# Own fetch steps at 56 and 60 of each 64, x normalised in pieces of 7 tiles, column numbers read from PSUM, attention in 26 batches of 32 with ScalarE weighting all heads

## The chip, the cores and the metric

One NeuronCore of a Trainium2 chip. The time is that of one execution on the device, in microseconds; the median of three runs is compared. The profile is of one further execution.

## The reference, cut to what matters

x is 6250 nodes of 256 numbers, with 106250 edges (src, dst), sorted by dst. Everything is float32.

```python
h = relu(layernorm(x))
hw = einsum(h, W)                                    # 4 heads of 64
e = leaky_relu(s1[:, src] + s2[:, dst], 0.2)         # s1, s2: hw times the two halves of a
alpha = softmax of e over the edges with one src     # edge_index_t = (src, dst), rows = src
x = x + relu(segment_sum(alpha * hw[:, dst], src))
h = relu(layernorm(x))
for k in range(5):
    agg = segment_sum(h[src] * norm, dst)
    h = h @ W0[k].T + agg @ W1[k].T
out = x + h
```

Each undirected edge is in the list both ways, so sums over one end can be taken over the sorted other end.

## The kernel before, in words

The edges are cut into 832 steps (STEPS) of 128 edges. For each step POOL gathers 128 rows of a table in HBM with one indirect DMA, DVE compares the step's node numbers (loc) with the column numbers 0 to 255 (iota_free) and so makes a onehot matrix, PE multiplies onehot and rows into a bank of PSUM, and DVE adds the bank into the sums at the step's first node tile. Four PSUM banks and onehots are in turn; onehots are made two steps ahead (AHEAD). A body is 16 steps (BODY) of 4 groups of 4 (GROUP). The order on each engine is the order of the code; the engines meet in counting semaphores only.

Input stage. SP loads w_att, a_att, x in two parts and the edge lists. DVE prepares the steps (L612 to L623), the masks of the softmax (L625 to L629), the score columns of the weights (L637, L638) and the statistics of x's 49 tiles (L583), then the layernorm (L589 to L601). PE turns the step numbers (L958 to L963), DVE copies them out (L659 to L668). Then for each of 49 tiles ACT normalises (L462), PE turns (L974), DVE copies (L683), PE projects (L985), DVE saves (L677) and SP sends to att_table (L342). POOL waits for all of it (L414 to L416).

Attention. POOL gathers steps (L422) into a ring of 64 slots, of which a slot is free again when PE has summed its step. Steps go in batches (BATCHES): 25 of 32, then 16, 8 and 8. Work for the next batch is laid behind certain steps of the present one (PHASES: place the scores, L708; carries; weights, L739 to L760; turn them on PE, L1036 to L1039). ACT takes the exponential (L472), places the weights (L474) and multiplies three heads' columns of each row by them (L481), 96 pieces a batch; DVE does the fourth head (weight_last, L771) for groups of 4 steps. DVE adds to ACC (L799) and begins a batch at L784. Small matrix products for the later layers (PRODUCT, L1005) lie behind two steps of a batch. Afterwards x is loaded again and the attention's result is added on POOL (L430).

Layers. Five times POOL gathers all steps (L441) into a ring of 16 slots, but not the own steps: of each 64 (APART) step 28 (OWN_ACT) is fetched by ACT and step 60 (OWN_SP) by SP, with 128 DMAs of one row each (L279) from indices loaded before (L268), into two buffers each (horner's last matrix, wA). PE's products are at L1144, DVE's compares at L764 and adds at L896; in layers 1 to 4 bodies from the fourth on carry a dense product (L1155) with copies and scalings on DVE (L914, L923, L933). POOL may gather a group of 4 when the group 16 steps before is summed. ACT runs fetch_layer for all 13 groups first and then finish_tiles, which scales each finished node tile (L533, L538) and sends it to the table of the next layer (L535). POOL, SP and ACT start a layer when the whole table is written. SP also stores x to res_table ahead of layer 1.

Of the kernel before, what the change touches and what calls it, by code (L numbers as in the profile page):

```python
# [22 lines left out]
P = 128  # L23
# [29 lines left out]
OWN_ACT, OWN_SP = 2 * BODY - GROUP, APART - GROUP  # L53
# [22 lines left out]

def program(nc, x, src, dst, w_att, a_att, w0, w1, out):
# [107 lines left out]
    scores_ps = psum[:, BANKS, 0:2 * P].rearrange("p (v e) -> p v e", v=2)  # L185
    scale_ps = p_ps[0:CH, P:P + 3]
# [5 lines left out]
    edge_in, src_in, x_in, w_in, a_in = S("edge_in"), S("src_in"), [S("x_in0"), S("x_in1")], S("w_in"), S("a_in")  # L192
# [12 lines left out]
    att_landed = [S(f"att_landed{b}") for b in range(4)]  # L205
# [90 lines left out]
    def slots(c):  # L296
        return (c % 2) * HALF if c <= 2 * PAIRED else BATCHES[c][1] - BATCHES[2 * PAIRED][1]

    def landing(c):
        return c % 2 if c < len(BATCHES) - 2 else c - len(BATCHES) + 4  # L300

    def landed(c):
        return 16 * sum(b[0] for j, b in enumerate(BATCHES[:c + 1]) if landing(j) == landing(c))

    with nc.Block() as block:

        @block.sync
        def _(sp):

            HX = NB // 2 * U  # L310
            sp.dma_start(X[:, 0:HX, :], x[0:HX * P, :].rearrange("(n p) f -> p n f", p=P)).then_inc(x_in[0], 16)
            sp.dma_start(wA[:, :, 0:D], w_att.rearrange("(c p) f -> p c f", p=P)).then_inc(w_in, 16)
            sp.dma_start(a_bc, a_att.rearrange("h o -> (h o)").partition_broadcast(P)).then_inc(a_in, 16)
            sp.wait_ge(cleared, 1)
            for v, chk in ((dst, cur), (src, schk)):
# [4 lines left out]
            sp.dma_start(X[:, HX:NT - 1, :], x[HX * P:(NT - 1) * P, :].rearrange("(n p) f -> p n f", p=P)).then_inc(x_in[1], 16)  # L320
            sp.dma_start(X[0:LAST, NT - 1, :], x[(NT - 1) * P:N, :]).then_inc(x_in[1], 16)
# [52 lines left out]
            sp.dma_start(X[0:LAST, NT - 1, :], x[(NT - 1) * P:N, :]).then_inc(x_in[1], 16)  # L374
# [817 lines left out]
```

## Time and profile before

| | us |
|---|---|
| median of 3 runs | 6632.84 (6624.58 to 6635.44) |
| profiled execution, its time | 6630.58 |
| its span | 6628.5 |

| engine | busy us | share | instructions |
|---|---|---|---|
| PE (matmul) | 5144.1 | 78% | 24157 |
| DVE | 5124.0 | 77% | 11928 |
| POOL | 4683.7 | 71% | 4941 |
| ACT | 833.3 | 13% | 3020 |

The stages on the time axis of the profile: input 0 to 140, attention's gathers 140 to 1195 and its last adds to 1265, the passage to the layers until 1416, and then five layers that start at 1416.2, 2469.9, 3509.1, 4547.5 and 5589.1. Busy shares say little here, since four engines work in a chain for each step; what counts is which of them is never idle. The indirect DMAs count as busy on POOL, but the 0.30 us between them do not.

### The profile page before, as it was taken

What the parts mean: (1) busy time and instruction counts of PE and PEld (TensorE: products, weight loads), DVE (VectorE), ACT (ScalarE), POOL (GpSimd) and SP (SyncE); (2) the same over time, 40 slices, a digit from 0 to 9 for tenths busy, and PEclk for the clock granted to TensorE, in tenths of its full rate; (3) what the DMA queues carried; (4) which work ended last, traced back from release to release, by engine and by line L of the source; (5) the groups of instructions that cost most, each with busy time, mean ns of one, the idle gap of its engine ahead of it and who ended that gap; (6) DMA issues with size and microseconds to landing.
All of it is one profiled execution on the core that took longest, in us unless ns stands there. A gap on an engine that the chain in (4) does not pass through costs nothing.

```text
span 6628.5 us, 156329 instructions
## 1 busy us (share of the span) xinstructions
PE 5144.1 (78%) x24157; PEld 4086.8 (62%) x24157; DVE 5124.0 (77%) x11928; ACT 833.3 (13%) x3020; POOL 4683.7 (71%) x4941
## 2 busy tenths in 40 slices
PE   4577777658888887888886888886888887777777
PEld 3577766546666665666665666665666665566665
DVE  5677777858888877777786888876888887777777
ACT  1455566410000010000010000000000001000001
POOL 1777777337777776777776777776777777677777
PEclk9789899779999999999998999998999999999999
DMA  3444444233333343333353333344333344333334
GB/s 119 115 120 116 111 117 112 64 114 104 110 109 108 108 138 98 110 109 108 108 144 94 110 109 109 108 132 143 110 109 109 108 114 133 99 110 109 109 108 139
DMA packets 354249, 746.63 MB, mean 113 GB/s; under 512 B 101915, under 2 KB 197970, under 8 KB 353522
## 3 DMA queue, kind: packets, MB, share of 16 engines
q0 software_dynamic: 233136, 640.34, 34.2%
q1 hardware_dynamic: 68372, 58.67, 2.8%
q10 hardware_dynamic: 52014, 40.69, 1.9%
q14 instruction: 608, 4.98, 0.2%
q8 instruction: 119, 1.95, 0.1%
HBM read 686.35 MB, written 52.95 MB: 112 GB/s over the span
## 4 chain that ended last, share of the span: by engine, by line
PE 19%; issue 15%; POOL 9%; DVE 9%; DMA 4%; DVEq 3%; ACTq 3%; ACT 0%
PE psum L1144 19%; POOL RING L441 9%; DMA RING<-y_table,gidx 4%; DVE onehot L764 3%; DVE RING L896 3%; DVE BOTH L896 3%; ACTq L279 2%; DVEq L896 1%; DVEq L240 1%; ACTq L275 1%; DVEq L889 1%; DVEq L764 0%; PE psum L1155 0%; DVE tileT L914 0%; DMA y_table<-ybuf 0%
## 5 line engine op out<-in xcount | busy, mean ns | idle before, releaser
L441 POOL DMA_INDIRECT RING<-y_table,gidx x4025 | 3830.1, 952 | 1438.9 <-issue 1057.2
L1144 PE MATMUL psum<-RING,onehot 128*128 128x256 f32 x16120 | 3851.1, 388 | 882.2 <-DVE onehot L764 327.6
L1144 PEld LDWEIGHTS psum<-RING,onehot 128*128 128x128 f32 x16120 | 2954.3, 191 | 1749.2 <-DVE onehot L764 1050.6
L896 DVE TENSOR_TENSOR BOTH<-BOTH,psum 128x512 f32 x2496 | 1708.1, 684 | 494.3 <-PE psum L1144 486.5
L764 DVE TENSOR_SCALAR onehot<-iota_free,loc 128x256 f32<-128x256 f32 x4162 | 1558.7, 375 | 304.6 <-PE psum L1144 202.5
L896 DVE TENSOR_TENSOR RING<-RING,psum 128x512 f32 x1664 | 1137.6, 684 | 320.5 <-PE psum L1144 319.2
L422 POOL DMA_INDIRECT RING<-att_table,gidx x832 | 802.1, 964 | 387.0 <-issue 237.6
L1052 PE MATMUL psum<-onehot,RING 128*87 128x128 f32 x4992 | 726.2, 305 | 196.4 <-DVE onehot L767 113.5
L1052 PEld LDWEIGHTS psum<-onehot,RING 128*87 128x87 f32 x4992 | 650.7, 177 | 255.7 <-DVE onehot L767 135.7
L481 ACT ACTIVATE RING<-RING 128x64 f32<-128x64 f32 x2496 | 598.5, 335 | 0.3
L799 DVE TENSOR_TENSOR BOTH<-BOTH,psum 87x384 f32 x832 | 456.7, 549 | 126.5 <-PE psum L1052 122.0
L533 ACT ACTIVATE ybuf<-BOTH,dinv 128x256 f32 (+1 forms) x98 | 49.8, 508 | 2046.2 <-DVE BOTH L896 1100.2
L533 ACT ACTIVATE ybuf<-RING,dinv 128x256 f32 (+1 forms) x98 | 49.8, 508 | 2031.0 <-DVE RING L896 1099.1
L767 DVE TENSOR_SCALAR onehot<-iota_free,BOTH 128x128 f32<-128x128 f32 x832 | 255.4, 307 | 39.9 <-issue 32.6
L1155 PE MATMUL psum<-horner,tileT 128*128 128x256 f32 x980 | 243.5, 379 | 0.0
L1155 PEld LDWEIGHTS psum<-horner,tileT 128*128 128x128 f32 x980 | 186.2, 190 | 25.3
L1144 PE MATMUL psum<-horner,onehot 128*128 128x256 f32 x260 | 76.0, 417 | 146.3 <-DMA horner<-y_table 135.8
L1144 PEld LDWEIGHTS psum<-horner,onehot 128*128 128x128 f32 x260 | 46.7, 199 | 172.5 <-issue 163.0
L538 ACT ACTIVATE BOTH<-BOTH,dout (+1 forms) x49 | 24.9, 508 | 1012.8 <-issue 919.3
L430 POOL TENSOR_TENSOR RING<-RING,ybuf 128x256 f32<-128x256 f32 x49 | 35.4, 722 | 107.6 <-DVE ybuf L838 107.6
L1015 PE MATMUL psum<-ident,BOTH 128*128 128x128 f32 (+2 forms) x56 | 13.8, 333 | 105.4 <-DVE BOTH L708 105.4
L771 DVE TENSOR_TENSOR RING<-RING 128x256 f32<-128x256 f32 x208 | 84.6, 417 | 2.0 <-ACT RING L474 2.0
(175 smaller groups left out, 1416.3 us busy)
## 6 DMA issues: line engine op xcount, KB each, us to landing
horner<-y_table ACTq DMA_DIRECT2D x8320, 1.0 KB
wA<-y_table SPq DMA_DIRECT2D x8320, 1.0 KB
RING<-y_table,gidx POOLq DMA_INDIRECT x4025
y_table<-ybuf ACTq DMA_DIRECT2D x196, 128.0 KB
RING<-att_table,gidx POOLq DMA_INDIRECT x832, 2.8
y_table<-ybuf SPq DMA_DIRECT2D x49, 128.0 KB
res_table<-RING SPq DMA_DIRECT2D x1, 6272.0 KB, 25.2
BOTH<-res_table SPq DMA_DIRECT2D x1, 6272.0 KB, 29.4
```

The source lines that it names most:

```text
L279: engine.dma_start(fetch[who][u:u + 1, b, :], y_table[(k - 1) % 2][bass.ds(n, 1), :]).then_inc(fetched[who][k - 1][b], 16)
L422: pool.indirect_dma_start(ring[:, q % SLOTS, :], None, att_table, bass.IndirectOffsetOnAxis(ap=gidx[:, t + s:t + s + 1], axis=0)).then_inc ...
L441: pool.indirect_dma_start(rows[:, t % BODY, :], None, table, bass.IndirectOffsetOnAxis(ap=gidx[:, t:t + 1], axis=0)).then_inc(rows_landed[ ...
L481: last = act.activation(r, r, ACT.Copy, scale=ring[:, at + s, D + hd:D + hd + 1])
L533: act.activation(ybuf[:, u, 0:D], tile, ACT.Copy, scale=dinv[:, bass.ds(n, 1)]).then_inc(y_ready, 1)
L764: nc.vector.tensor_scalar(onehot[:, slot, :], iota_free[:], loc[:, col], None, ALU.is_equal).then_inc(onehot_ready, 1)
L767: nc.vector.tensor_scalar(onehot[:, slot, 0:P], iota_free[:, 0:P], loc_u[:, col], None, ALU.is_equal).then_inc(onehot_ready, 1)
L799: nc.vector.tensor_tensor(t, t, psum[0:CH, s % BANKS, 0:3 * P].rearrange("p (c e) -> p c e", c=3), ALU.add).then_inc(step_added, 1)
L896: return nc.vector.tensor_tensor(t, t, agg[:, b, :].rearrange("p (w f) -> p w f", w=2), ALU.add)
L1052: last = nc.tensor.matmul(psum[0:CH, s % BANKS, w * P:(w + 1) * P], ring[:, at + s, w * CH:(w + 1) * CH], onehot[:, s % BANKS, 0:P], start ...
L1144: last = nc.tensor.matmul(agg[:, s, w * D:(w + 1) * D], onehot[:, s, w * P:(w + 1) * P], fetch[who][:, b, :] if who else rows[:, h * GROUP ...
L1155: last = nc.tensor.matmul(dps[:, v, 0:D], tileT[:, 0, c, :], horner[:, LAYERS - k - v, c, :], start=(c == 0), stop=(c == 1))
```

## The change

ACT's own step is 60 and SP's 56 of each 64. x comes in seven pieces of 7 tiles, each with its own semaphore, and its statistics and layernorm are done piece by piece between the projections; ACT saves the projections; the source numbers, from which the gather's indices come, are turned near the end of the projections; everything on the dst side (steps, masks, the masks' store on SP's queue) comes after the projections. The column numbers are copied once to PSUM and the layers' compares read them there. The attention has 26 batches of 32, with later phases and earlier products; ACT weights all four heads in the first 24 batches.

```diff
-OWN_ACT, OWN_SP = 2 * BODY - GROUP, APART - GROUP
+
+OWN_SP, OWN_ACT = APART - 2 * GROUP, APART - GROUP
...
-PAIRED = 12
-
-BATCHES = []
-for size in [HALF] * (2 * PAIRED + 1) + [16, 8, 8]:
-    done = sum(b[0] for b in BATCHES)
-    BATCHES.append((size, done, STEPS - done - size))
-
-
-PHASES = {32: (8, 10, 13, 16, 23), 16: (3, 5, 8, 10, 14), 8: (0, 1, 3, 5, 6)}
-
-PRODUCT = (26, 30)
+
+BATCHES = [(HALF, done, STEPS - done - HALF) for done in range(0, STEPS, HALF)]
+
+SHARED = len(BATCHES) - 2
+
+
+PHASES = (16, 18, 20, 23, 29)
+
+PRODUCT = (2, 6)
...
+    iota_ps = psum[:, BANKS, 0:W]
...
-            HX = NB // 2 * U
-            sp.dma_start(X[:, 0:HX, :], x[0:HX * P, :].rearrange("(n p) f -> p n f", p=P)).then_inc(x_in[0], 16)
+            def load_x(g):
+                end = min((g + 1) * U, NT - 1)
+                sp.dma_start(X[:, g * U:end, :], x[g * U * P:end * P, :].rearrange("(n p) f -> p n f", p=P)).then_inc(x_in[g], 16)
+
+            load_x(0)
             sp.dma_start(wA[:, :, 0:D], w_att.rearrange("(c p) f -> p c f", p=P)).then_inc(w_in, 16)
             sp.dma_start(a_bc, a_att.rearrange("h o -> (h o)").partition_broadcast(P)).then_inc(a_in, 16)
+            for g in range(1, NB):
+                load_x(g)
             sp.wait_ge(cleared, 1)
-            for v, chk in ((dst, cur), (src, schk)):
+            sp.dma_start(X[0:LAST, NT - 1, :], x[(NT - 1) * P:N, :]).then_inc(x_in[NB - 1], 16)
+            for v, chk in ((src, schk), (dst, cur)):
...
-            sp.wait_ge(masks_ready, 1)
-            sp.dma_start(mask_table.rearrange("(c p) x -> p c x", p=P), step_masks.rearrange("p c v e -> p c (v e)")).then_inc(masks_sent, 16)
-            sp.dma_start(any_table.rearrange("(c p) v -> p c v", p=P), step_any).then_inc(masks_sent, 16)
...
+            sp.wait_ge(masks_ready, 1)
+            sp.dma_start(mask_table.rearrange("(c p) x -> p c x", p=P), step_masks.rearrange("p c v e -> p c (v e)")).then_inc(masks_sent, 16)
+            sp.dma_start(any_table.rearrange("(c p) v -> p c v", p=P), step_any).then_inc(masks_sent, 16)
...
-            sp.wait_ge(step_summed, BATCHES[2 * PAIRED + 1][1] + CREDIT)
-            sp.dma_start(X[:, 0:XT, :], x[0:XT * P, :].rearrange("(n p) f -> p n f", p=P)).then_inc(x_in[0], 16)
-            sp.wait_ge(step_summed, BATCHES[2 * PAIRED + 2][1] + CREDIT)
-            sp.dma_start(X[:, XT:NT - 1, :], x[XT * P:(NT - 1) * P, :].rearrange("(n p) f -> p n f", p=P)).then_inc(x_in[1], 16)
-            sp.dma_start(X[0:LAST, NT - 1, :], x[(NT - 1) * P:N, :]).then_inc(x_in[1], 16)
+            sp.wait_ge(step_summed, STEPS - HALF + CREDIT)
+            sp.dma_start(X[:, 0:XT, :], x[0:XT * P, :].rearrange("(n p) f -> p n f", p=P)).then_inc(x_again[0], 16)
+            sp.wait_ge(step_summed, STEPS + CREDIT)
+            sp.dma_start(X[:, XT:NT - 1, :], x[XT * P:(NT - 1) * P, :].rearrange("(n p) f -> p n f", p=P)).then_inc(x_again[1], 16)
+            sp.dma_start(X[0:LAST, NT - 1, :], x[(NT - 1) * P:N, :]).then_inc(x_again[1], 16)
...
-            pool.wait_ge(steps_copied, 1)
+            pool.wait_ge(gidx_ready, 1)
...
+            def deviation(g):
+                act.wait_ge(var_ready, g + 1)
+                act.activation(rstd[:, g * U:(g + 1) * U], rstd[:, g * U:(g + 1) * U], ACT.Sqrt).then_inc(std_ready, 1)
+
+            deviation(0)
+
+            def normalise(n):
+                g = n // U
+                if n % U == 0:
+                    act.wait_ge(norm_ready, g + 1)
+                if n % U == 1 and g + 1 < NB:
+                    deviation(g + 1)
+                act.wait_ge(h_tr, n + 1)
+                act.activation(tileS[:, n % 2, :], X[:, n, :], ACT.Relu, bias=shift[:, n:n + 1], scale=rstd[:, n:n + 1]).then_inc(h_ready, 1)
+
+            def save(n):
+                u = n % PAIR
+                if u % U == 0 and n >= PAIR:
+                    act.wait_ge(att_sent[u // U], n // PAIR * SENT)
+                act.wait_ge(proj_ready, n + 3)
+                act.activation(y_slot(u), dps[:, n % 2, 0:PX], ACT.Copy).then_inc(proj_copied, 1)
+
+            for n in range(NT + 2):
+                if n < NT:
+                    normalise(n)
+                if n >= 2:
+                    save(n - 2)
...
-                    for hd in range(HEADS - 1):
+                    for hd in range(HEADS - (c >= SHARED)):
...
+            def input_statistics(g):
+                dve.wait_ge(x_in[g], 32 if g == NB - 1 else 16)
+                for n in range(g * U, (g + 1) * U):
+                    nc.vector.bn_stats(input_stats[:, n, :], X[:, n, :])
+                layernorm(input_stats, g * U, (g + 1) * U)
+
+
+            input_statistics(0)
+            scores_columns()
+            layernorm_end(1, 0, U)
+            input_statistics(1)
+            for n in range(NT):
+                g = n // U
+                dve.wait_ge(h_tr, n + 3)
+                dve.wait_ge(proj_ready, n + 1)
+                nc.vector.tensor_copy(tileT[:, n % 2, :, :], tps[:, n % 2, 0:D].rearrange("p (c m) -> p c m", c=2)).then_inc(hT_ready, 1)
+                if n % U == 2 and g + 1 < NB:
+                    layernorm_end(g + 2, (g + 1) * U, (g + 2) * U)
+                if n % U == 3 and g + 2 < NB:
+                    input_statistics(g + 2)
+                if n == (NB - 2) * U + 3:
+                    dve.wait_ge(src_in, 48)
+                    nc.vector.tensor_copy(srowf, schk).then_inc(src_f, 1)
+                if n == (NB - 1) * U + 3:
+                    dve.wait_ge(srcT, 1)
+                    for b in range(2):
+                        w = min(STEPS - b * 512, 512)
+                        last = nc.vector.tensor_copy(gidx[:, b * 512:b * 512 + w], agg[:, 2 + b, 0:w])
+                    last.then_inc(gidx_ready, 1)
...
-            def make_onehot(slot, col):
-
-                nc.vector.tensor_scalar(onehot[:, slot, :], iota_free[:], loc[:, col], None, ALU.is_equal).then_inc(onehot_ready, 1)
+            def make_onehot(slot, col, columns=iota_ps):
+
+                nc.vector.tensor_scalar(onehot[:, slot, :], columns, loc[:, col], None, ALU.is_equal).then_inc(onehot_ready, 1)
...
             def weight_last(c, done, at, g):
+                if c < SHARED:
+                    return
...
+            nc.vector.tensor_copy(iota_ps, iota_free[:])
...
+            turn(0)
+            for n in range(NT):
+                if n + 1 < NT:
+                    turn(n + 1)
+                if n == (NB - 1) * U:
+                    pe.wait_ge(src_f, 1)
+                    for c in range(SC):
+                        last = nc.tensor.transpose(agg[:, 2 + c // 4, c % 4 * P:(c % 4 + 1) * P], srowf[:, c, :], ident[:])
+                    last.then_inc(srcT, 1)
+                pe.wait_ge(hT_ready, n + 3)
+                pe.wait_ge(proj_copied, n + 1)
+                for c in range(2):
+                    last = nc.tensor.matmul(dps[:, n % 2, 0:PX], tileT[:, n % 2, c, :], wA[:, c, :], start=(c == 0), stop=(c == 1))
+                last.then_inc(proj_ready, 1)
...
-                        pe.wait_ge(weighted_last, g0 + s // GROUP + 1)
+                        if c >= SHARED:
+                            pe.wait_ge(weighted_last, (c - SHARED) * (HALF // GROUP) + s // GROUP + 1)
...
-                if u != OWN_SP % BODY:
+                if u not in (OWN_SP % BODY, OWN_ACT % BODY):
                     empty = k - 1 if u == EMPTY % BODY else 0
                     return ((k - 1) * FETCHES + g) * 64 + (16 * (j + 1) - 16 * empty)
-                return ((k - 1) * FETCHES + g) * 32 + 16 * (1 + (j > 1))
+                return ((k - 1) * FETCHES + g) * 48 + 16 * (j + 1)
```

## Rows read from the trace of the kernel before

**Rows 1.** The page's costliest groups: busy us, mean ns, idle before.
```profile
L441 POOL DMA_INDIRECT RING<-y_table,gidx x4025 | 3830.1, 952 | 1438.9 <-issue 1057.2
```

**Rows 2.** Timeline: start us, us, engine, line; POOL and DVE in the attention.
```profile
140.26 1.13 POOL L422 DMA_INDIRECT RING<-att_table,gidx  x1 [133.90 <-DMA att_table<-ybuf]
...
1194.54 0.94 POOL L422 DMA_INDIRECT RING<-att_table,gidx  x1 [0.30 <-issue]
...
1264.38 0.55 DVE L799 TENSOR_TENSOR BOTH<-BOTH,psum 87x384 f32 x1 [0.20 <-DVE BOTH L799]
```

**Rows 3.** Waits: engine, line, waited for: us in total, times, longest.
```profile
POOL RING L441 <- PE psum L1144: 272.1, 554, 31.1
...
PE psum L1144 <- DMA horner<-y_table: 135.8, 5, 37.4
...
DVE BOTH L708 <- DMA RING<-att_table,gidx: 87.3, 20, 25.6
...
POOL RING L422 <- PE psum L1052: 15.5, 51, 0.3
```

**Rows 4.** Timeline of POOL: layer starts, and gathers after a long wait.
```profile
1416.16 0.97 POOL L441 DMA_INDIRECT RING<-y_table,gidx  x1 [67.04 <-DMA y_table<-ybuf]
...
1500.77 0.94 POOL L441 DMA_INDIRECT RING<-y_table,gidx  x1 [31.12 <-PE psum L1144]
...
2469.91 0.94 POOL L441 DMA_INDIRECT RING<-y_table,gidx  x1 [12.46 <-DMA y_table<-ybuf]
...
5661.18 0.94 POOL L441 DMA_INDIRECT RING<-y_table,gidx  x1 [18.64 <-PE psum L1144]
```

**Rows 5.** Timeline of SP's and ACT's queues at two layer starts.
```profile
1415.37 17.69 SPq L268 DMA_DIRECT2D BOTH<-in_src  x2
1440.02 62.19 SPq L279 DMA_DIRECT2D wA<-y_table  x128
...
1424.57 68.36 ACTq L279 DMA_DIRECT2D horner<-y_table  x128
...
2471.92 61.95 ACTq L279 DMA_DIRECT2D horner<-y_table  x128
```

**Rows 6.** Timeline of ACT: tiles 1, 46 and 49 of layer 1.
```profile
2330.99 0.51 ACT L533 ACTIVATE ybuf<-BOTH,dinv 128x256 f32 x1 [921.39 <-DVE BOTH L896]
...
2423.83 0.51 ACT L533 ACTIVATE ybuf<-BOTH,dinv 128x256 f32<-128x256 f32 x1 [1.15 <-DVE BOTH L896]
...
2466.79 0.51 ACT L533 ACTIVATE ybuf<-BOTH,dinv 128x256 f32<-128x256 f32 x1 [18.13 <-DVE BOTH L896]
```

**Rows 7.** Groups by shape: busy us, mean ns, idle before.
```profile
L933 DVE TENSOR_SCALAR BOTH<-psum,sqdeg 128x256 f32 x49 | 23.4, 478 | 0.0
```

**Rows 8.** Timeline of DVE: two adds of layer 2, sixteen steps apart.
```profile
2544.02 0.67 DVE L896 TENSOR_TENSOR RING<-RING,psum 128x512 f32 x1
...
2559.97 0.69 DVE L896 TENSOR_TENSOR RING<-RING,psum 128x512 f32 x1
```

**Rows 9.** Timeline of DVE and POOL: a compare and the gather beside it.
```profile
2499.80 0.35 DVE L764 TENSOR_SCALAR onehot<-iota_free,loc 128x256 f32<-128x256 f32 x1
...
2499.92 1.04 POOL L441 DMA_INDIRECT RING<-y_table,gidx  x1 [0.30 <-PE psum L1144]
```

**Rows 10.** Timeline of DVE and PE in the input stage.
```profile
50.90 16.39 DVE L583 BATCH_NORM_STATS2 ybuf<-RING  x49 [0.37 <-DVE wA L638]
...
83.72 0.38 PE L974 MATMUL psum<-ident,onehot 128*128 128x128 f32 x2
...
84.84 0.38 PE L974 MATMUL psum<-ident,onehot 128*128 128x128 f32 x2
```

**Rows 11.** Timeline of DVE and ACT late in the attention.
```profile
1156.52 0.29 DVE L708 COPY BOTH<-RING 128x256 f32<-128x256 f32 x1 [5.09 <-DMA RING<-att_table,gidx]
...
1183.62 0.15 DVE L784 TENSOR_TENSOR BOTH<-BOTH,psum 87x3 f32 x1
...
1176.62 23.02 ACT L481 ACTIVATE RING<-RING 128x64 f32<-128x64 f32 x96
```

More of the change, by code:

```diff
@@ L191, in program @@
     cleared, consts, selectors = S("cleared"), S("consts"), S("selectors")
[L192 removed]
+    edge_in, src_in, x_in, w_in, a_in = S("edge_in"), S("src_in"), [S(f"x_in{g}") for g in range(NB)], S("w_in"), S("a_in")
+    x_again = [S("x_again0"), S("x_again1")]
+    src_f, srcT, gidx_ready = S("src_f"), S("srcT"), S("gidx_ready")
     dve_step, pool_step = S("dve_step"), S("pool_step")
@@ L204, in program @@
     indices_in = {who: [S(f"indices_{who}{b}") for b in range(2)] for who in ("sp", "act")}
-    att_landed = [S(f"att_landed{b}") for b in range(4)]
+    att_landed = [S(f"att_landed{b}") for b in range(2)]
     masks_in = [S("masks_in0"), S("masks_in1")]
@@ L296, in slots @@
     def slots(c):
-        return (c % 2) * HALF if c <= 2 * PAIRED else BATCHES[c][1] - BATCHES[2 * PAIRED][1]
-    def landing(c):
-        return c % 2 if c < len(BATCHES) - 2 else c - len(BATCHES) + 4
+        return c % 2 * HALF
     def landed(c):
-        return 16 * sum(b[0] for j, b in enumerate(BATCHES[:c + 1]) if landing(j) == landing(c))
+        return 16 * HALF * (c // 2 + 1)
     with nc.Block() as block:
@@ L609, in _, with scores_columns @@
                                   ident[0:HEADS, 0:HEADS].unsqueeze(1).broadcast_to([HEADS, HALF, HEADS]))
+            def scores_columns():
+                dve.wait_ge(w_in, 16)
+                dve.wait_ge(a_in, 16)
+                a4 = a_bc.rearrange("p (h s o) -> p h s o", h=HEADS, s=2)
+                pr = prod.rearrange("p (h o) -> p h o", h=HEADS)
+                for c in range(2):
+                    for half, col in ((1, D), (0, HD)):
+                        link(nc.vector.tensor_tensor(pr, wA[:, c, 0:D].rearrange("p (h o) -> p h o", h=HEADS), a4[:, :, half, :], ALU.mult))
+                        link(nc.vector.tensor_reduce(wA[:, c, col:col + HEADS], pr, AX.X, ALU.add))
+                dve.engine_nop().then_inc(wext_ready, 1)
+            def input_statistics(g):
[25 more added lines that the diff above has]
+                    last.then_inc(gidx_ready, 1)
             dve.wait_ge(edge_in, 16 * 11)
@@ L620, in _ @@
                 nc.vector.tensor_scalar(locf[:, c, :], drowf[:, c, :], tile_f[:, 1, c:c + 1], None, ALU.add)
-                nc.vector.tensor_scalar(locuf[:, c, :], drowf[:, c, :], negbase[:, c:c + 1], None, ALU.add)
-            dve.wait_ge(src_in, 48)
-            nc.vector.tensor_copy(srowf, schk).then_inc(steps_f, 1)
+                last = nc.vector.tensor_scalar(locuf[:, c, :], drowf[:, c, :], negbase[:, c:c + 1], None, ALU.add)
+            last.then_inc(steps_f, 1)
             nc.vector.tensor_tensor(step_masks[:, :, 2, :], cur, following, ALU.is_equal)
@@ L629, in _ @@
             nc.vector.tensor_reduce(step_any, step_masks, AX.X, ALU.min).then_inc(masks_ready, 1)
-            dve.wait_ge(w_in, 16)
-            dve.wait_ge(a_in, 16)
-            a4 = a_bc.rearrange("p (h s o) -> p h s o", h=HEADS, s=2)
-            pr = prod.rearrange("p (h o) -> p h o", h=HEADS)
-            for c in range(2):
-                for half, col in ((1, D), (0, HD)):
-                    link(nc.vector.tensor_tensor(pr, wA[:, c, 0:D].rearrange("p (h o) -> p h o", h=HEADS), a4[:, :, half, :], ALU.mult))
-                    link(nc.vector.tensor_reduce(wA[:, c, col:col + HEADS], pr, AX.X, ALU.add))
-            dve.engine_nop().then_inc(wext_ready, 1)
-            dve.wait_ge(x_in[0], 16)
-            statistics(X, 0, NB // 2)
-            dve.wait_ge(x_in[1], 32)
-            statistics(X, NB // 2, NB)
-            layernorm()
-            layernorm_end(1)
             def in_order(out, of):
-                for b, first, end in ((1, 512, STEPS), (0, 2 * HALF, 512)):
+                for b, first, end in ((1, 512, STEPS), (0, 0, 512)):
                     to = out[:, STEPS - end:STEPS - first].rearrange("p (n k) -> p n k", k=HALF)
-                    nc.vector.tensor_copy(to[:, ::-1, :], of(b, first - b * 512, end - b * 512).rearrange("p (n k) -> p n k", k=HALF))
-                for size, done, t in BATCHES[2 * PAIRED:]:
-                    last = nc.vector.tensor_copy(out[:, done:done + size], of(0, t, t + size))
+                    last = nc.vector.tensor_copy(to[:, ::-1, :], of(b, first - b * 512, end - b * 512).rearrange("p (n k) -> p n k", k=HALF))
                 return last
@@ L1057, in batch @@
                         b = 1 - c % 2
-                        for phase, behind in enumerate(PHASES[size]):
+                        for phase, behind in enumerate(PHASES):
                             if s == behind and phase == 1:
```

134 lines of the change are left out of this document (43 added, 91 removed).

## The prediction

> **What bounds the kernel now.** I read the page's costliest groups first, then the waits, then POOL's timeline, and last the stretches that the change touches.
>
> POOL gathers one row per edge for each step: 832 gathers in the attention, 805 in each of five layers [rows 1]. A gather takes 952 ns on average in the layers [rows 1], and some 0.30 us of issue follow it, so POOL makes one in 1.25 us. In the attention POOL goes from 140.3 to 1195.5 us [rows 2], 1.268 a gather, and its only wait behind PE there is 15.5 us in 51 pieces, each as long as an issue [rows 3]: 832 gathers fill 1055.2 us without a hole. DVE is the one that waits: it stands 87.3 us in 20 pieces for rows to land [rows 3]. So the attention ends at POOL's start, plus 1055 us, plus a tail of 69.5 us until the last add at 1264.9 [rows 2]. In the layers POOL's pitches are whole as well. I looked through the starts of all 4025 gathers: beside the five layer starts only five pitches are over 1.9 us, one in each layer, with 31.12, 18.33, 17.69, 18.92 and 18.64 us before them (the first and the last are in [rows 4]); that is 104.7 us. What makes them: PE waits five times, 135.8 us in sum, for ACT's fetched row of step 28 [rows 3]. ACT starts its 128 row DMAs when the layer starts and needs 62 us for them (2471.9 to 2533.9, in layer 1 68.4 from 1424.6) [rows 5], but PE reaches step 28 after 28 x 1.25 = 35 us. Then the 16-slot ring is full and POOL stands.
>
> **The change part by part.** The sum is made against the profiled execution (6628.5 us span, 6630.6 us), which is 2.3 us under the median 6632.8.
>
> Own steps. ACT's step moves from 28 to 60 and SP's from 60 to 56 of each 64. The numbers of DMAs, of gathers (62 of 64) and of index loads stay. PE now comes to step 56 some 70 us after the layer's first gather plus about 3.5 us to land: in layer 2 at 2543; ACT's fetch ends at 2533.9, and SP's takes the same 62 us beside it [rows 5], so with 2 us to land they lead by 7 us. In layers 2 to 5 the stalls go: 73.6 us less four issues, 72.4. Layer 1 is different. SP's queue is behind the 6.3 MB res_table store there, its first index loads take 17.7 us, its fetch runs 1440.0 to 1502.2 [rows 5] and lands at about 1504, while PE comes to step 56 at 1416.2 + 70 + 3.5 = 1489.7 and POOL is stopped at gather 72, reached at 1416.2 + 70 x 1.25 = 1503.7; steps 56 to 59 then take until 1508.3. So of the 31.1 us 4.6 stay and 26.2 go. Sum: -98.6 us.
>
> What is late next: ACT may start to finish tiles only after its last fetch. That is released by its own step of the group before the one before, now 32 steps or 32 x 1.21 = 38.8 us later. In layer 1 ACT works off 46 waiting tiles from 2331.0 to 2423.8 and then waits for the last three, the last at 2466.8 [rows 6]. Moved by 38.8 it does tile 46 at 2462.6 and tiles 47 to 49 at 1.6 us each, the last at 2467.5, 0.7 us late; the other layers come to 0 to 0.9. I take +2 us in all, bounds 0 and +15 (a backlog tile at the 2.06 us of the looped ones for the rest).
>
> Column numbers in PSUM. The onehot compare of the layers (4160 of them) reads iota from PSUM. The trace has no such compare; the nearest is a 128x256 tensor_scalar from PSUM with 478 ns [rows 7], against 0.35 us for a compare from SBUF [rows 9]. So +0.13 us of DVE a step, bounds 0 and 0.2 (0.13 and half as much again, should PE's writes to PSUM get in its way). Cover: right after the stall DVE and PE run free, 16 adds in 15.95 us [rows 8], 16.8 with the dense pieces; POOL needs 15.5 x 1.25 = 19.4. With 16 x 0.13 DVE needs 18.1 to 18.9: it stays hidden, with 0.5 to 1.3 us a body left instead of 2.6. At 0.16 a step that cover is gone; every 0.01 beyond costs 0.16 us a body, 42 us over 260. Exposed is only each layer's end, where DVE works off some 6 steps: +0.6 us x 5 = +3. The gain: gathers are 946 ns in the median and 952 in the mean, because 273 are over 0.98 us. In 84% of these a compare starts 0.1 to 0.3 us ahead of the gather, against 7% of the others (one of them: [rows 9]). If these go, (952 - 946) x 4025 = 24 us; a part of them stands beside the copy on line 914, which stays: -22, bounds 0 and -48 (all gathers at the shortest, 940).
> The Trainium skill, SBUF — State Buffer, "SBUF: two separate sides", says that a two-port vector operation holds the port pair that it shares with GpSimd for its whole length and the other side is blocked fully. The rows agree that the two meet, but gathers beside an idle DVE (from 2469.9 on) take the same 0.94 to 0.95 as most beside compares [rows 4]. By the rule taken word for word on every meeting the gain would be far larger; by the rows it ends at 48 us, which is a rival below.
>
> Input stage. Before, DVE waits for the edge lists until 35.6, prepares steps and masks, takes the statistics of all 49 tiles (16.39 us) at 50.9 and the projections run at 1.11 us a tile until 137; the first gather is at 140.3 [rows 2, 10]. After, statistics go in groups of 7 as x lands, the edge work goes behind the projections, and ACT saves the projections instead of DVE (0.43 us each). x's first piece of 21 tiles took 10.6 us to land, so 7 tiles land by about 5 us. Statistics of 7: 2.3 us plus 1.5 for their seven linked operations; score columns 3.6 us once w_att is there (by 12); second group's statistics 3.9: the loop starts at 17.8. Per tile PE needs 1.11 and I take 1.13; five times DVE's 3.9 us block lies between two copies, of which 0.6 to 0.7 is slack: 3.3 each. 49 x 1.13 + 5 x 3.3 + 2.5 for the source columns = 74.4. Loop end 92.2, last save 93.7, and 3.1 us to the first gather as before: 97, taken as 98. Bounds 92 and 115 (a slower clock of PE between blocks). Gain 42 us. The moved edge and step work (4.6 + 6.4 + 4.5 us), the masks' way out (7.5 us) on SP's queue behind the 49 saves and the 16 us memset end at about 130; their cover is the first batch's landing at 98 + 40 + 3 = 141. Before they were on the path, after they are free up to 11 us of slip.
>
> Attention. weight_last (417 ns, 8 a batch) leaves DVE for 24 batches, and ACT does 128 instead of 96 pieces: 30.7 instead of 23.0 us a batch [rows 11]. The scores of the next batch are placed behind step 16 instead of 8. DVE's work per batch falls from 35.5 to 33; POOL's is 40.6. ACT's chain after a placement D: weights 12 us later, turned behind step 29, placed at D+17.3, rows of group 3 at D+32.7, next placement at about D+38: 2.5 us under 40.6. So POOL still bounds; gain from fewer meetings of DVE and POOL 4 us (bounds 0 and 15, all of the 18 ns that 1.268 is over 1.25, x 832), loss if the chain is over 40.6.
> Tail: at POOL's end DVE stands at step 16 of the last batch but one. From 1156.5 (behind step 8) to the next batch at 1183.6 DVE took 27.1 us [rows 11]; less 8 steps of 0.82 and six weight_last that is 18.3; a 2 us wait for ACT; then 32 steps of 0.74, eight weight_last and two register loads, 28 us. With landing: 52 us instead of 69.5, -17.5. The next stage needs x again; its second part is loaded after step 832 instead of 816, but the tile that needs it comes 48 us on: free.
>
> Sum: -98.6 + 2 + 3 - 22 - 42 - 4 - 17.5 = -179, 6451.5; as a median 2.3 more: 6454 us.
>
> **The rivals.**
> A, as above: 6454, its own range 6435 to 6478, chance 0.50.
> B, the slow gathers stay: the meetings may come from the adds, which stay beside the gathers as before. +22 to +26: 6478. Chance 0.13.
> C, ACT's chain in the attention takes over: a batch at 43 instead of 40.6, 26 x 2.4 = 62 us: 6516. For it: four weightings a step are 0.96 us and the placement waits for step 29; against: 2.5 us are left. 0.12.
> D, the input loop runs at a slower clock or blocks cost more: POOL starts at 108 to 118: 6470. 0.10.
> E, the port rule holds more widely and all gathers fall to 940 ns, -26 beyond A: 6428. 0.07.
> F, the moved steps don't clear the stalls: two queues that fetch together past 64 us more than alone; each layer would keep 5 us or more, and ACT's late finishing 3: 6495. 0.04; rows 5 speak against it.
> G, slower than before: the compare from PSUM makes DVE the bound in the layers. The other parts give 157 us over 260 bodies, 0.6 us each; a body must take over 19.4 + 0.6 = 20.0 us, so the compare must cost 0.2 us or more a step beyond its 0.30 (with dense pieces); at 0.22 a body is 20.3 and the time 6630 + 260 x 0.3 = 6708. The PSUM reader of rows 7 shows a good half of that. 0.04.
>
> **How the numbers follow.** Below 6420 and above 6520 lie G and the ends of C and D; the range is 6420 to 6520. A measurement tells about 0.2% (13 us) from no change. Faster by more: all but G and a little, 0.94; within it 0.02; slower 0.04.
>
> **What would show it.** POOL's pitches over 1.9 us: none in layers 2 to 5, one of 5 us in layer 1. Gathers in the layers: mean 946 to 948. The compare: about 0.48 us. First gather at 98, attention's last add at 1201, DVE still waiting for landed rows in the attention, cycle of placements 40.5. ACT's finishing without waits until tile 48. Wrong if DVE's waits for PE in the layers vanish (G), if POOL waits for PE in the attention (C), or if PE's clock is low before 100 us (D).

## The result, and the profile after

The changed kernel takes 6487.35 us (median of 4 runs, 6479.06 to 6488.41) against 6633.75 for the kernel before: a ratio of 0.9779, 95% interval 0.9762 to 0.9796. The forecast was 6454, with 6420 to 6520 as its range. Its profiled execution took 6479.06 us, 151.5 less than the one of before; the terms below are made between these two. It is the fastest of the four (the others took 6487 to 6488), so some 5 of the 33 us by which the median lies over the forecast are in no row below.

| part | forecast, us | measured, us |
|---|---|---|
| first gather of the attention | -42 | 140.3 to 97.4: -42.8 |
| stretch of the attention's gathers | -4 | 1055.2 to 1044.1: -11.1 |
| tail to the attention's last add | -17.5 | 69.5 to 49.4: -20.1 |
| passage to layer 1's first gather | 0 | 151.2 to 151.5: +0.3 |
| the five layers, first to last gather | -98.6 and -22 | 5159.4 to 5061.9: -97.5 |
| last gather to the next layer's first, or to the end | +5 | 53.0 to 72.9: +19.9 |
| sum | -179 | -151.3 |

The page after: busy us, mean ns, idle before. The first line answers to [rows 1].

```profile
L445 POOL DMA_INDIRECT RING<-y_table,gidx x4025 | 3806.6, 946 | 1382.5 <-issue 1051.5
...
L773 DVE TENSOR_SCALAR onehot<-psum,loc 128x256 f32<-128x256 f32 x4160 | 1977.2, 475 | 276.0 <-PE psum L1157 221.4
...
L426 POOL DMA_INDIRECT RING<-att_table,gidx x832 | 790.9, 951 | 347.1 <-issue 230.6
...
L496 ACT ACTIVATE RING<-RING 128x64 f32<-128x64 f32 x3264 | 781.5, 337 | 0.2
```

The layers' gathers fell by 23.5 us in sum (3830.1 to 3806.6), and the compare from PSUM takes 475 ns. ACT's weighting grew by a third (598.5 us before) and is still far from being the bound.

POOL's timeline after: the starts of layers 2 to 5, and every pitch (time from one gather's start to the next one's) over 1.9 us. Of the small ones in layer 1 the first three stand; there are nine, 64 steps or a multiple of it apart. It answers to [rows 4].

```profile
1436.95 0.94 POOL L445 DMA_INDIRECT RING<-y_table,gidx  x1 [7.28 <-PE psum L1157]
1506.13 0.94 POOL L445 DMA_INDIRECT RING<-y_table,gidx  x1 [1.48 <-PE psum L1157]
1584.41 0.94 POOL L445 DMA_INDIRECT RING<-y_table,gidx  x1 [0.97 <-PE psum L1157]
1662.68 0.94 POOL L445 DMA_INDIRECT RING<-y_table,gidx  x1 [1.03 <-PE psum L1157]
...
2385.70 0.95 POOL L445 DMA_INDIRECT RING<-y_table,gidx  x1 [20.95 <-DMA y_table<-ybuf]
...
3405.22 0.94 POOL L445 DMA_INDIRECT RING<-y_table,gidx  x1 [12.81 <-DMA y_table<-ybuf]
...
4424.29 0.94 POOL L445 DMA_INDIRECT RING<-y_table,gidx  x1 [12.60 <-DMA y_table<-ybuf]
...
4525.49 0.94 POOL L445 DMA_INDIRECT RING<-y_table,gidx  x1 [13.98 <-PE psum L1157]
...
5458.07 0.94 POOL L445 DMA_INDIRECT RING<-y_table,gidx  x1 [13.54 <-DMA y_table<-ybuf]
```

Of 104.7 us of stalls 21.3 are left: 7.3 in layer 1, forecast in kind, and 14.0 in layer 4, not forecast. Layer 1 also has small waits, 1.5 us once and then 1 us every 78.27 us (1584.41 to 1662.68), that is every four bodies. Its end, the time from its last gather to the first of layer 2, grew from 12.5 to 21.0 us.

SP's queue at the start of layer 4 after, and what PE waited for:

```profile
4423.57 0.43 SPq L395 DMA_DIRECT2D BOTH<-res_table  x1
4424.23 20.16 SPq L272 DMA_DIRECT2D BOTH<-in_src  x2
4454.64 62.32 SPq L283 DMA_DIRECT2D wA<-y_table  x128
```

```profile
4518.50 2.05 PE L1157 MATMUL psum<-wA,onehot 128*128 128x256 f32 x4 [17.76 <-DMA wA<-y_table]
```

SP's fetch of step 56 started only at 4454.6, 30 us after the layer. Its index loads were issued behind the 6.3 MB load of res_table, and that load landed at 4453.1. In layer 2 of the kernel before, ACT's fetch began 2 us after the layer [rows 5]. The run with this load moved, below, shows that the order was the cause.

### The profile page after: what moved, and what is told of

Same layout as the page of the kernel before. It is cut to its first block, busy times and chain, and to the rows that moved or that the text cites. A ratio compares the mean times of both kernels' runs of the same rounds, so it can differ in the third digit from the quotient of the medians.

```text
span 6477.2 us, 156321 instructions
## 1 busy us (share of the span) xinstructions
PE 5172.6 (80%) x24117; PEld 4021.1 (62%) x24117; DVE 5348.0 (83%) x11689; ACT 1027.8 (16%) x3839; POOL 4646.2 (72%) x4925
## 4 chain that ended last, share of the span: by engine, by line
PE 18%; issue 16%; POOL 10%; DVE 9%; DMA 5%; DVEq 4%; SPq 1%; ACT 0%; POOLq 0%; ACTq 0%
PE psum L1157 17%; POOL RING L445 10%; DMA RING<-y_table,gidx 5%; DVE onehot L773 3%; DVE BOTH L908 3%; DVE RING L908 3%; DVEq L908 1%; DVEq L244 1%; DVEq L773 1%; PE psum L1168 1%; SPq L283 1%; DMA BOTH<-in_src 0%; DVEq L901 0%; DVE tileT L926 0%; DVE BOTH L941 0%
## 5 line engine op out<-in xcount | busy, mean ns | idle before, releaser
L445 POOL DMA_INDIRECT RING<-y_table,gidx x4025 | 3806.6, 946 | 1382.5 <-issue 1051.5
L1157 PE MATMUL psum<-RING,onehot 128*128 128x256 f32 x16120 | 3918.6, 391 | 875.7 <-DVE onehot L773 318.3
L1157 PEld LDWEIGHTS psum<-RING,onehot 128*128 128x128 f32 x16120 | 2902.6, 190 | 1862.5 <-DVE onehot L773 1213.8
L773 DVE TENSOR_SCALAR onehot<-psum,loc 128x256 f32<-128x256 f32 x4160 | 1977.2, 475 | 276.0 <-PE psum L1157 221.4
L908 DVE TENSOR_TENSOR BOTH<-BOTH,psum 128x512 f32 x2496 | 1687.7, 676 | 284.5 <-PE psum L1157 282.5
L1065 PE MATMUL psum<-onehot,RING 128*87 128x128 f32 x4992 | 699.1, 300 | 189.2 <-DVE onehot L776 80.1
L496 ACT ACTIVATE RING<-RING 128x64 f32<-128x64 f32 x3264 | 781.5, 337 | 0.2
L1065 PEld LDWEIGHTS psum<-onehot,RING 128*87 128x87 f32 x4992 | 632.5, 173 | 238.4 <-DVE onehot L776 99.2
L1157 PE MATMUL psum<-wA,onehot 128*128 128x256 f32 x260 | 69.9, 392 | 31.8 <-DMA wA<-y_table 28.3
L1157 PEld LDWEIGHTS psum<-wA,onehot 128*128 128x128 f32 x260 | 48.9, 194 | 44.3 <-issue 32.9
```

Of the source, the lines that this page charges most:

```text
L445: pool.indirect_dma_start(rows[:, t % BODY, :], None, table, bass.IndirectOffsetOnAxis(ap=gidx[:, t:t + 1], axis=0)).then_inc(rows_landed[ ...
L496: last = act.activation(r, r, ACT.Copy, scale=ring[:, at + s, D + hd:D + hd + 1])
L773: nc.vector.tensor_scalar(onehot[:, slot, :], columns, loc[:, col], None, ALU.is_equal).then_inc(onehot_ready, 1)
L908: return nc.vector.tensor_tensor(t, t, agg[:, b, :].rearrange("p (w f) -> p w f", w=2), ALU.add)
L1065: last = nc.tensor.matmul(psum[0:CH, s % BANKS, w * P:(w + 1) * P], ring[:, at + s, w * CH:(w + 1) * CH], onehot[:, s % BANKS, 0:P], start ...
L1157: last = nc.tensor.matmul(agg[:, s, w * D:(w + 1) * D], onehot[:, s, w * P:(w + 1) * P], fetch[who][:, b, :] if who else rows[:, h * GROUP ...
```

## The experiments

Each is measured beside the kernel before on the same chip. Those chips ran the kernel before in 6624 to 6626 us, where the changed kernel's ratio makes 6478 to 6480; this is what "the changed kernel" means in times below. The expectations of four runs (own steps alone, PSUM alone, without PSUM, fourth head) count from the first chip's 6634 and 6487 instead, so there the differences are to be compared and not the times. For layers and stretches the profiles are compared.

**The own steps alone.** The kernel before with

```diff
-OWN_ACT, OWN_SP = 2 * BODY - GROUP, APART - GROUP
+OWN_SP, OWN_ACT = APART - 2 * GROUP, APART - GROUP
...
-                if u != OWN_SP % BODY:
+                if u not in (OWN_SP % BODY, OWN_ACT % BODY):
...
-                return ((k - 1) * FETCHES + g) * 32 + 16 * (1 + (j > 1))
+                return ((k - 1) * FETCHES + g) * 48 + 16 * (j + 1)
```

> The kernel before with the own steps at 56 (SP) and 60 (ACT) and nothing else of the change. Theory 1 (the stalls of POOL are the cause, and what is left of them is the queue of SP): of 104.7 us of POOL stalls about 5 stay in layer 1 and, from the profile of the changed kernel, 13 in layer 4, where SP's index loads lie behind the load of res_table; the layers' ends stay within 1 us each of before, since DVE's compare is unchanged. Time 6634 - 86 = 6548, 6542 to 6556. Rival 1 (ACT's later finishing lengthens each layer's end by 3 us or more): 6565 or more, with 12 to 16 us from the last gather of a layer to the first of the next.

Measured: 6550.18 us against 6626.01, ratio 0.9885 (0.987 to 0.99). That is 76 us less, where 86 were expected. Its stalls, in POOL's timeline:

```profile
1510.29 0.95 POOL L441 DMA_INDIRECT RING<-y_table,gidx  x1 [7.45 <-PE psum L1144]
...
4592.41 0.95 POOL L441 DMA_INDIRECT RING<-y_table,gidx  x1 [13.51 <-PE psum L1144]
```

These are the same two stalls as in the changed kernel, without its other parts. The layers' ends are 14.0, 11.3, 11.6, 12.3 and 11.4 us, 60.5 in sum against 53.0. Each is 1.5 us longer, more than theory 1 said and less than rival 1; this is most of what is missing of the 86.

**The column numbers in PSUM alone.** The kernel before with

```diff
+    iota_ps = psum[:, BANKS, 0:W]
...
-                nc.vector.tensor_scalar(onehot[:, slot, :], iota_free[:], loc[:, col], None, ALU.is_equal)
+                nc.vector.tensor_scalar(onehot[:, slot, :], columns, loc[:, col], None, ALU.is_equal)
...
+            nc.vector.tensor_copy(iota_ps, iota_free[:])
```

> The kernel before with the column numbers of the layers' compares in PSUM and nothing else. Theory 1: gathers fall from 952 to 946 ns (-24 us), but DVE is late at the layers' ends as in the changed kernel (some +20 us there and in layer 1), so 6630, 6622 to 6634. Rival 2 (the longer compare is hidden and costs at most 1 us a layer): 6612 or less.

Measured: 6632.39 us against 6626.01, ratio 1.0009 (0.9999 to 1.0018): no gain, where 4 us were expected. The layers' gathers do get shorter (14 over 0.98 us instead of 273), but layer 1 grows from 1041.3 to 1051.3 us and its end from 12.5 to 20.9. Two of its small waits and the end:

```profile
2351.30 0.94 POOL L442 DMA_INDIRECT RING<-y_table,gidx  x1 [1.40 <-PE psum L1146]
2390.97 0.94 POOL L442 DMA_INDIRECT RING<-y_table,gidx  x1 [1.23 <-PE psum L1146]
...
2488.78 0.94 POOL L442 DMA_INDIRECT RING<-y_table,gidx  x1 [20.92 <-DMA y_table<-ybuf]
```

**The changed kernel without it.**

```diff
-            def make_onehot(slot, col, columns=iota_ps):
+            def make_onehot(slot, col, columns=iota_free[:]):
```

> The changed kernel with its compares from SBUF again. Theory 1: gathers back at 952 ns (+24 us), the nine waits of about 1 us in layer 1 gone (-8), the time from the last gather of layer 1 to the first of layer 2 back from 21 to 12.5 us and the other ends shorter by 2 to 3 us each (-19): 6487 - 3 = 6484, 6478 to 6492. Rival 2 (PSUM is worth its full gain and the longer layer ends are ACT's late finishing): 6509, with the ends as in the changed kernel.

Measured: 6475.59 us against 6626.01, ratio 0.9773 (0.976 to 0.9787). It is 4 us under the changed kernel, where 3 were expected, and the same within the intervals (the changed kernel's ratio is 0.9779). In the profile the two halves of theory 1 are both there: layers 2, 3 and 5 are some 4 us longer from first to last gather (1009.8 to 1011.4 instead of 1006.2 to 1006.7), layer 1 is 7 us shorter (1015.5) and its end 6 us:

```profile
1434.86 0.94 POOL L445 DMA_INDIRECT RING<-y_table,gidx  x1 [7.41 <-PE psum L1157]
...
2370.40 0.94 POOL L445 DMA_INDIRECT RING<-y_table,gidx  x1 [14.62 <-DMA y_table<-ybuf]
```

**PSUM in layers 2 to 5 only.**

```diff
-                make_onehot((s + AHEAD) % BANKS, bass.ds(i * BODY + s + AHEAD, 1))
+                make_onehot((s + AHEAD) % BANKS, bass.ds(i * BODY + s + AHEAD, 1), iota_free[:] if q == 1 else iota_ps)
```

> The changed kernel with the compares of layer 1 alone from SBUF, those of layers 2 to 5 from PSUM. By the two earlier runs a layer 1 from SBUF is 13 us shorter from its first gather to layer 2's (1030 against 1043), while layers 2 to 5 from PSUM are 3 us shorter each (1019 against 1022). If only layer 1's DVE is over POOL's pace: some 13 us under the changed kernel and 8 to 12 under the all-SBUF one, a ratio to before of 0.9755 to 0.9765. If the compares are a matter of indifference there: 0.978.

Measured: 6465.23 us against 6624.25, ratio 0.9759 (0.9746 to 0.9772): 13 us under the changed kernel, 9 under the all-SBUF one by the ratios. Layer 1 takes 1015.9 us with an end of 14.6; layers 2, 3 and 5 stay at 1006.5. The intervals of the ratios overlap, but the profiles are clear: layer 1 with its end is 13 us shorter, and the other layers stay within 0.5 us. So it is layer 1 alone in which the longer compare costs more than it gives.

**The own steps put back in the changed kernel.**

```diff
-OWN_SP, OWN_ACT = APART - 2 * GROUP, APART - GROUP
+OWN_ACT, OWN_SP = 2 * BODY - GROUP, APART - GROUP
```

and the counts of landings as before.

> The changed kernel with the own steps back at 28 (ACT) and 60 (SP). Theory 1: the five stalls of 17 to 31 us come back and those of 7 and 14 go, +83 us, and the waits of 1 us in layer 1 go in part: 6480 + 80 = 6560 on this chip, 6553 to 6567. Rival 1 (moving the steps was worth less beside the other parts): under 6545.

Measured: 6555.79 us against 6625.62, ratio 0.9894 (0.9879 to 0.9909): 76 us over the changed kernel. The stalls are back, 31.1, 18.9, 18.1, 18.9 and 18.9 us:

```profile
1425.91 0.94 POOL L445 DMA_INDIRECT RING<-y_table,gidx  x1 [31.07 <-PE psum L1157]
...
5589.69 0.94 POOL L445 DMA_INDIRECT RING<-y_table,gidx  x1 [18.90 <-PE psum L1157]
```

The ends of layers 2 to 5 are 11.0, 11.3, 12.0 and 11.5 us here, 12.8, 12.6, 13.5 and 13.0 in the changed kernel and 9.3, 10.2, 10.6 and 10.4 before. So the moved steps add 1.5 us to an end and PSUM 1.3.

**x's store and load off SP's way.** The changed kernel with the store on ACT's queue ahead of the second normalisation, and the load of layer 4 in two parts:

```diff
             act.wait_ge(norm_ready, NB + 1)
+            act.dma_start(res_table.rearrange("(n p) f -> p n f", p=P), res3).then_inc(res_sent, 16)
...
-            sp.dma_start(res_table.rearrange("(n p) f -> p n f", p=P), res3).then_inc(res_sent, 16)
...
+        if early:
+            early()
+            for b in range(2):
+                rows_of(b, b, so_far[b] + 1)
+                load_indices(b + 2, b)
+            later()
```

`early` loads tiles 0 to 13 behind the index loads and `later` the other 35; DVE waits for these ahead of body 17.

> The changed kernel with the store of x for the end on ACT's queue ahead of the projections of the second part, and its load in layer 4 in two parts, 14 tiles behind SP's index loads and 35 behind SP's second fetch. Theory 4 (the two stalls that are left, 7.3 us in layer 1 and 14.0 in layer 4, come from index loads that lie behind 6.3 MB on SP's queue): both go, or at most 2 us stay in layer 4, -19 us, ratio 0.975. Rival 4 (two queues that fetch together are too slow for step 56): the stalls stay over 5 us each.

Measured: 6453.77 us against 6624.25, ratio 0.9742 (0.9727 to 0.9757), 24 us under the changed kernel. Both stalls are gone. All pitches over 1.9 us that are left in the layers besides their starts:

```profile
2121.57 0.94 POOL L458 DMA_INDIRECT RING<-y_table,gidx  x1 [1.01 <-PE psum L1179]
2199.86 0.94 POOL L458 DMA_INDIRECT RING<-y_table,gidx  x1 [1.00 <-PE psum L1179]
2375.12 0.95 POOL L458 DMA_INDIRECT RING<-y_table,gidx  x1 [20.96 <-DMA y_table<-ybuf]
```

Layer 4 takes 1007.0 us instead of 1020.2, layer 1 1010.0 instead of 1022.4. Only two of layer 1's nine small waits are left, near its end. The likely reason is that without the stall DVE starts with no backlog and needs most of the layer to fall a ring behind. The 5 us beyond the expected 19 are the seven waits that went, at 0.7 us over the usual 0.3 each.

**POOL's memset held back.**

```diff
+            pool.wait_ge(y_ready, 1)
             pool.memset(SUMS[0], 0.0).then_inc(acc_clear, 1)
```

> The changed kernel with POOL's 10.8 us memset of the sums held back until DVE has made the first row of the table. In both profiles a DVE operation of 49 columns from SBUF takes 11.3 us just beside this memset. Theory 5 (DVE is shut out of SBUF by POOL's memset): the operation falls to about 0.2 us, the passage from the attention's last add to layer 1 is 10 us shorter, ratio 0.9764. Rival 5 (the long record is a wait for something else): no change of the passage, within 2 us.

Measured: 6468.89 us against 6624.25, ratio 0.9765 (0.975 to 0.978), 9 us under the changed kernel. The passage from the attention's last add to layer 1 takes 141.7 us instead of 151.5. DVE in the changed kernel beside the memset, then the same operations in this run:

```profile
1264.34 10.76 POOL L435 MEMSET BOTH<- 128x12800 f32 x1
```

```profile
1263.86 11.29 DVE L854 TENSOR_SCALAR dinv<-degree 128x49 f32<-128x49 f32 x1
1264.43 10.72 DVE L857 BATCH_NORM_STATS2 ybuf<-RING 128x6 f32<-128x256 f32 x3
```

```profile
1263.69 0.59 DVE L855 TENSOR_SCALAR dinv<-degree 128x49 f32<-128x49 f32 x1
1264.28 1.08 DVE L858 BATCH_NORM_STATS2 ybuf<-RING 128x6 f32<-128x256 f32 x3
...
1273.35 10.77 POOL L436 MEMSET BOTH<- 128x12800 f32 x1 [9.11 <-DVE ybuf L875]
...
1276.26 0.48 DVE L875 TENSOR_SCALAR ybuf<-psum,ysc 128x256 f32<-128x256 f32 x1 [0.46 <-PE psum L1121]
1276.66 0.42 DVE L880 COPY BOTH<-psum 128x256 f32<-128x256 f32 x1
```

The memset still takes 10.8 us, from 1273.4, but now lies beside DVE operations that read PSUM. These take 0.42 and 0.48 us beside it and behind it.

**The fourth head on DVE again.**

```diff
-SHARED = len(BATCHES) - 2
+SHARED = 0
```

> The changed kernel with the fourth head weighted by DVE in all 26 batches, as before the change. Theory 3 (the attention's gathers sped up from 1.268 to 1.255 us each because these DVE operations are gone): the gathers' stretch of the attention grows from 1044 to 1052 to 1055 us, time 6487 + 10 = 6497. Rival 3 (the later phases or the batches did it): the stretch stays at 1044 to 1046, time within 3 us of 6487.

Measured: 6494.72 us against 6626.01, ratio 0.9802 (0.9787 to 0.9817), 15 us over the changed kernel, where 10 were expected. The gathers' stretch is 1052.1 us instead of 1044.1, with 89 gathers over 0.98 us instead of 34 (134 before). So these DVE operations are what slowed the attention's gathers, 8 of the 11.1 us; the rest is not told apart. The tail stays at 48.7 us. In this run layer 1 was 6 us longer as well (its small waits are 1.6 us instead of 1.0), for which I have no reason.

**The phases of before.**

```diff
-PHASES = (16, 18, 20, 23, 29)
+PHASES = (8, 10, 13, 16, 23)
...
-PRODUCT = (2, 6)
+PRODUCT = (26, 30)
```

> The changed kernel with the phases of the kernel before for batches of 32 (scores placed behind step 8 instead of 16, products behind 26 and 30). Theory 6 (POOL bounds the attention either way, the phases only set how far DVE is when POOL ends): the gathers' stretch stays at 1044 us within 2, the tail grows by 8 steps, 5 to 7 us. Rival 6 (the later phases are what keeps POOL's ring free with ACT's longer weighting): POOL waits for PE, the stretch grows by 5 us or more.

Measured: 6486.18 us against 6624.25, ratio 0.9792 (0.9777 to 0.9807). That is 8 us over the changed kernel. The stretch is 1045.3 us instead of 1044.1, the tail 55.6 instead of 49.4: theory 6. The later phases are worth 6 us of tail and about 1 us in the stretch.

**The three gains together.** The changed kernel with the edits of the memset, of the store and load, and of the compares of layer 1.

> The changed kernel with the three gains together: compares of layer 1 from SBUF, the store and the load of x off SP's way, the memset held back. If they lie in separate places of the chain they add: 14 + 25 + 11 us under the changed kernel, 6480 - 50 = 6430 on this chip, ratio 0.970 to 0.9715. If one of them only made room for another's wait: 0.973 or more.

Measured: 6437.77 us against 6625.62, ratio 0.9716 (0.9703 to 0.973), faster than both kernels and some 41 us under the changed one. The single gains are 9, 24 and 13 us, so 4 to 6 us are missing from their sum, and 9 from the 50 that were expected. The edit of the store and the edit of the compares both take the small waits of layer 1, which are there to be taken once: by the single runs layer 1 is 12.4 and 6.5 us shorter, with both 12.9. POOL has no wait for PE over 1 us left in any layer. Two of its starts of layers:

```profile
2358.40 0.94 POOL L459 DMA_INDIRECT RING<-y_table,gidx  x1 [15.24 <-DMA y_table<-ybuf]
...
3377.37 0.94 POOL L459 DMA_INDIRECT RING<-y_table,gidx  x1 [12.56 <-DMA y_table<-ybuf]
```

**ACT's and SP's own steps exchanged.** The same with

```diff
-OWN_SP, OWN_ACT = APART - 2 * GROUP, APART - GROUP
+OWN_ACT, OWN_SP = APART - 2 * GROUP, APART - GROUP
```

> As the one with all three, but ACT's own step is 56 and SP's 60. Theory 7 (the layers' ends grew by 1.5 us each from DVE's lag over the last eight steps, of which two are own steps; ACT is under 1 us late): nothing moves by more than 1 us a layer, the time is within 5 us of the other. Rival 7 (ACT's finishing sets the ends): four steps earlier, each end is 1 to 1.5 us shorter and the time 5 to 8 us less.

Measured: 6438.84 us against 6625.62, ratio 0.9717 (0.9702 to 0.9732). The ends are 67.4 us in sum against 67.6: ACT's four steps of head start change nothing, so ACT's finishing does not set them. That the 1.5 us of the moved steps are DVE's lag, since the last eight steps have two own steps among them and POOL is done one step earlier, fits but is argued, not shown by a run of its own.

## Why the prediction was right or wrong

**The bound.** Right. POOL's gathers are the pace in the attention and the layers, before and after, and the stalls at step 28 come and go with the own steps, in both kernels (76 us each way, with the longer ends in it).

**Stalls, "in layers 2 to 5 the stalls go".** Right for 2, 3 and 5, wrong for layer 4: 14.0 us stay. The mechanism was in the prediction, but applied to layer 1 only. In front of layer 4 SP queues a load as large as layer 1's store, and I did not look past the first place at which the row of such a transfer mattered. The run with the load moved shows it. In layer 1 the size was 7.3 instead of 4.6 us. SP's rows landed as forecast, 88 us after the layer's start. But PE came back from a wait of 10.6 us at a granted clock of 0.50 (1430.4 to 1432.3) and 0.61 (until 1436.5), that is at the lower of its two levels (1.2 and 2.4 GHz) at first, and its steps 56 to 59 took 6.0 us instead of 4.3.

**The compare, "it stays hidden".** The time of one compare was right (475 ns, forecast 478) and so was its gain (-23.5 us of gather time, forecast -22). The step that failed is the cover: 16.8 us for a body with dense pieces was read in layer 2, and layer 1 has more in each body. DVE has a scaling and a link more there, and PE's dense product has eight matmuls instead of four. The kernel before, two adds of layer 1 sixteen steps apart while DVE works off its backlog, then PE's dense product in layers 1 and 2:

```profile
1574.81 0.69 DVE L896 TENSOR_TENSOR BOTH<-BOTH,psum 128x512 f32 x1
...
1593.57 0.69 DVE L896 TENSOR_TENSOR BOTH<-BOTH,psum 128x512 f32 x1
```

```profile
1580.77 1.89 PE L1155 MATMUL psum<-horner,tileT 128*128 128x256 f32 x8
...
2582.85 1.03 PE L1155 MATMUL psum<-horner,tileT 128*128 128x256 f32 x4
```

So layer 1's body needed 18.76 us already, and its cover was 0.6 us instead of 2.6. The charge was wrong too, to the other side. A compare from SBUF took 0.375 us on average and not 0.35, and a body without pause grew by 0.9 us and not by 2.1: 16.87 to 17.8 in layer 2, 18.76 to 19.55 in layer 1, against the run with the old own steps. With the forecast's 2.1 on layer 1's 18.76 a body would have been at 20.9 and that layer some 70 us longer; that the loss stayed small was not foreseen. In the changed kernel DVE and PE together need 78.27 us for four bodies of layer 1, 19.57 each, over POOL's 19.4. Of these DVE is busy 68.9 us and waits 7.7 for PE, so DVE is not the bound by itself; no run separates what its scaling adds from what PE's longer product adds. POOL waits 1 us in 64 steps and the layer ends with DVE a whole ring behind: 17.7 us from the last gather to the last add, 2364.8 to 2382.5. The longer compare cost 13 us in layer 1 with its end, beyond what it gave there, and 1.3 us at each other end, instead of 0.6 each. Layer 4, with one add and a link more than layer 2, kept under POOL's pace (18.15 us a body after its stall). So the edit as a whole was worth nothing measurable (1.0009 alone, 0.9773 without it against 0.9779 with it).

DVE at the end of layer 1 after, with the two scalings in a row that come behind one add of each dense body:

```profile
2377.44 0.67 DVE L908 TENSOR_TENSOR BOTH<-BOTH,psum 128x512 f32 x1
2378.34 0.48 DVE L935 SCALAR_TENSOR_TENSOR BOTH<-psum,sqdeg,BOTH 128x256 f32 x1 [0.23 <-issue]
2379.02 0.48 DVE L945 TENSOR_SCALAR RING<-psum,sqdeg 128x256 f32 x1 [0.20 <-DVE BOTH L935]
2379.42 0.47 DVE L773 TENSOR_SCALAR onehot<-psum,loc 128x256 f32<-128x256 f32 x1
```

**ACT's late finishing.** Right in its mechanism: ACT ends its backlog with tile 48 at 2380.2 and waits for the last one, so it does not set the end, and the exchange of steps confirms it. But the moved steps did lengthen each end by 1.5 us, 7.5 in all where the term had 2. The cause is open; DVE's lag is argued only.

```profile
2380.22 0.51 ACT L548 ACTIVATE ybuf<-BOTH,dinv 128x256 f32<-128x256 f32 x1 [1.14 <-DVE RING L945]
...
2382.58 0.51 ACT L548 ACTIVATE ybuf<-BOTH,dinv 128x256 f32<-128x256 f32 x1 [1.86 <-DVE BOTH L908]
```

**Input stage.** Right in its steps and its size: the first copy of the loop was forecast at 17.8 us and the first gather at 98.

```profile
17.83 0.42 DVE L646 COPY tileT<-psum 128x256 f32<-128x256 f32 x1
```

**Attention.** Right that POOL stays the bound and ACT does not take over: DVE still waited 58.5 us in 23 pieces for landed rows [rows 3]. The gathers' gain was mis-sized, -11.1 instead of -4. The forecast took about a quarter of the 15 us that all meetings with DVE could give, and DVE's fourth-head operations alone were worth 8. The tail was 20.1 instead of 17.5 us shorter.

**Rivals.** None of B to F came true as written. The part of G that was right is its mechanism, in one layer of five: the time of a compare was what the PSUM row said, not the longer one that G needed (G counts from 0.30 us for a compare from SBUF, where its row has 0.35), but the margin was smaller in layer 1 than the one I compared it with. All in all 28 us of the sum were missing between the profiles: 14 from the queue in layer 4, 3 in layer 1's stall, 7 from its small waits and 15 at the layers' ends, less 12 by which the attention (10.5) and the layers' gathers (1.5) did better; 1 us is not placed. That the attention's surplus hid 12 of nearly 40 us of misses is luck; without it the median would have been about 6499, still inside the range.

## What to carry to other kernels

Where one loop body serves several layers, read the margin of the engines that are about to become the bound in the fullest of them, best where they run without pause behind a stall; a cover of a few per cent holds in one layer and fails in the next. When a stall is moved away from a queue, list every large transfer that goes through that queue at any of its repeats, since small loads behind a large one can wait for all of it, as SP's index loads did. A long memset on POOL belongs beside DVE operations that read PSUM; beside DVE operations on SBUF it cost 10 us here.

## What the runs showed of the hardware

An operation of 49 columns on DVE took 11.3 us beside a memset of 10.8 us on POOL and 0.59 us without it, while DVE operations that read PSUM went on at 0.42 to 0.48 us beside the same memset. DVE's record starts 0.48 us ahead of the memset's, and still it was DVE that waited. Holding the memset back took 9.8 us off the passage. The kernel before has the same row of 11.3 us in a passage of the same length, and the prediction made no use of it. The gathers tell of the same meeting from the other side: 273 over 0.98 us in the layers with the compare from SBUF, 18 with it from PSUM. The Trainium skill, SBUF — State Buffer, "SBUF: two separate sides", describes an exclusive hold of the shared ports for a whole instruction; the memset agrees with it, but a meeting of compare and gather cost some 0.1 us, and most of them nothing. In the kernel before 3184 of the 4025 gathers overlap a compare. Of the 273 over 0.98 us, 262 are among the 393 with a compare that starts 0.05 to 0.20 us ahead of them; gathers with a compare that starts 0.3 us ahead, or with them, take 0.945 to 0.946 us.
